# Dealing a gated expert layer's work among the steps of a recurrence: order in a step, place of the silu, rule for a free bank

## The diff under test

- Within a step TensorE first takes the passes of chunks begun in an earlier step, then the down products, then the first passes of new chunks. Before, it took all passes and then, in the step's second half, the down products, which now stand in the first half.
- The silu stands in the step of its chunk's last pass where that step holds at most three of the chunk's passes, else one step later. Before, it always stood one step later. The multiplies follow it.
- `deal` counts the fixed passes of every stage in each step, aims at 4.9 units a step, holds a step to 5 where it can, deals a down product whole, lets a unit of a begun chunk go ahead of a down product that doesn't fit, and starts a new chunk or a down product only when the bank or the hidden values are due.
- `plan` places the multiplies and gathers by a count of VectorE's nanoseconds in each half step; a gather may move back by up to 7 steps.
- The places of the other stages in a window (`AT_IN1`, `AT_IN2`, `AT_FFN`) are new numbers.

```diff
--- before.py
+++ after.py
@@ -51,9 +51,19 @@
 
 
 
-ROOM = 5.2
-TAKEN = {8: 2, 10: 2.5, 11: 2, 15: 1.6, 21: 2, 23: 2.5, 24: 2, 27: 1.6, 36: 2, 39: 1.2, 43: 2, 46: 1.2}
-DVE_BUSY = (13, 15, 25, 27, 39, 51)
+MOST, ROOM = 5, 4.9
+VECTOR_FREE, VECTOR_FRONT, VECTOR_ROOM = 169, 245, 412
+PASSES = dict(turned=1.2, project_v=2, project_u=2, project_b=0.6, read_out=1.6, logits=0.5)
+VECTOR_NS = dict(stats_x=210, moments_x=110, normed=250, y=220, stats_y=210, moments_y=110, x=220, stats=210,
+                 moments=110, low=210, top_logit=90, total=90, inv_total=90, top_probs=90, top_index=180,
+                 inv_pair=80, inverse=160)
+MULTIPLY_NS, GATHER_NS = 200, 275
+REACH = 7
+EARLY = 3
 EPS = 1e-5
 GUARD = 1e-20
 X_SCALE = 16.0
@@ -83,25 +93,21 @@
 
 
 
-AT_IN1 = dict(stats_x=1, moments_x=2, normed=10, gate0=26, gate1=27,
-              inverse0=28, inverse1=36, inverse2=44, inverse3=45, inverse4=58, inverse5=62,
-              inverse6=66, inverse7=69,
-              rstd_y=3, rstd_x=6, biased=22, saved=40,
-              turned=17, project_v=21, project_u=23, project_b=23, y=20, affine=18, gate_tanh=24)
-AT_IN2 = dict(read_out=31, y=31, stats_y=32, moments_y=34, normed=40, gate0=51, inverse0=52, gate1=61,
-              inverse1=65, inverse2=74, inverse3=75, inverse4=80, inverse5=86, inverse6=90, inverse7=104,
-              biased=33, rstd_y=35,
-              turned=43, project_v=47, project_u=49, project_b=49, affine=44, gate_tanh=50)
+AT_IN1 = dict(stats_x=1, moments_x=6, rstd_y=7, rstd_x=9, normed=10, turned=12, affine=13, project_v=15, y=15,
+              project_b=17, project_u=17, biased=18, gate_tanh=18, gate0=20, inverse0=26, inverse1=29,
+              gate1=34, saved=40, inverse2=43, inverse3=44, inverse4=46, inverse5=49, inverse6=72, inverse7=83)
+AT_IN2 = dict(read_out=31, y=31, biased=33, stats_y=33, moments_y=34, rstd_y=35, normed=39, turned=41,
+              affine=42, project_v=44, project_b=46, project_u=46, gate_tanh=49, gate0=51, inverse0=52,
+              gate1=57, inverse1=57, inverse2=62, inverse3=69, inverse4=87, inverse5=98, inverse6=108,
+              inverse7=123)
 AT_JOIN = dict(read_out=55, x=55)
 AT_FFN = dict(
-    a=dict(stats=72, moments=76, normed=84, low=103, top_logit=99, total=108, inv_total=111,
-           top_probs=115, top_index=116, inv_pair=122,
-           rstd=77, exps=100, probs=112, pair=116, mix=123,
-           turned=87, logits=93, high=88, full=89, logits_copied=96),
-    b=dict(stats=56, moments=57, normed=70, low=79, top_logit=83, total=93, inv_total=94,
-           top_probs=98, top_index=100, inv_pair=107,
-           rstd=58, exps=84, probs=95, pair=99, mix=108,
-           turned=73, logits=79, high=74, full=75, logits_copied=82))
+    a=dict(stats=36, moments=39, rstd=40, normed=44, turned=52, high=61, full=71, logits=91, logits_copied=95,
+           low=101, top_logit=102, exps=103, total=111, inv_total=112, probs=113, top_probs=115, pair=116,
+           top_index=116, inv_pair=120, mix=121),
+    b=dict(stats=56, moments=58, rstd=59, normed=65, turned=67, high=68, full=70, logits=74, logits_copied=78,
+           low=79, top_logit=80, exps=81, total=89, inv_total=93, probs=94, top_probs=97, pair=98,
+           top_index=107, inv_pair=115, mix=116))
 
 IN1 = dict(
     dve=["stats_x", "moments_x", "normed", *(f"inverse{n}" for n in range(PIECES))],
@@ -314,46 +320,117 @@
 
             return SECOND_SPAN if n == 0 else SPAN
 
+        tables = (IN1, AT_IN1), (IN2, AT_IN2), (JOIN, AT_JOIN), (FFN_IN, AT_FFN["a"]), (FFN_IN, AT_FFN["b"])
+        taken = [0.0] * STEPS
+        vector = [[0, 0] for _ in range(STEPS)]
+        for stage_steps, at in tables:
+            for step, passes in PASSES.items():
+                if step in at:
+                    taken[at[step] // 2 % STEPS] += passes
+            for step in stage_steps["dve"] + (["low"] if "low" in at else []):
+                vector[at[step] // 2 % STEPS][at[step] % 2] += VECTOR_NS[step.rstrip("01234567")]
+        filled, made = {}, {}
+        def silu_slot(slots):
+            return max(slots) + (0 if slots.count(max(slots)) <= EARLY else 1)
         def deal(n):
 
             first, end = span_of(n)
-            room = [ROOM - TAKEN.get(slot % STEPS, 0) for slot in range(first, end + STEPS)]
+            room = [ROOM - taken[slot % STEPS] for slot in range(first, end + STEPS)]
             if n == 0:
                 room[:START - first] = [much + SECOND_ROOM for much in room[:START - first]]
             share = 10 * JOBS / sum(room[:end - first])
-            slots, slot, left = [], 0, room[0] * share
-            while len(slots) < 10 * (JOBS + BEHIND):
-                while left < 0.5:
-                    slot += 1
-                    left += room[slot] * share
-                slots.append(n * STEPS + first + slot)
-                left -= 1
-            return slots
+            todo = [(j, u) for j in range(JOBS + BEHIND) for u in range(10) if u not in (1, 3)]
+            dealt, slot, left, begun = {}, n * STEPS + first, room[0] * share, False
+            def size(unit):
+                return 2 if unit[1] < 4 else 1
+            def real(unit):
+                return unit[0] >= BEHIND if unit[1] < 4 else unit[0] < JOBS
+            def free(unit):
+                if n < 1 or not real(unit) or unit[1] in range(5, 10):
+                    return True
+                chunk = n * JOBS + unit[0] - (2 if unit[1] == 4 else BEHIND)
+                return chunk not in made or slot >= made[chunk] + (2 if begun else 3)
+            def fits(unit):
+                return slot < START or not real(unit) or filled.get(slot, taken[slot % STEPS]) + size(unit) <= MOST
+            while todo:
+                product = next((unit for unit in todo if unit[1] > 3), todo[0])
+                if free(todo[0]) and left >= size(todo[0]) - 0.5 and (fits(todo[0]) or left > 4):
+                    unit = todo.pop(0)
+                elif left >= 0.5 and todo[0][1] < 4 and product[1] > 3 and fits(product) and free(product):
+                    unit = product
+                    todo.remove(unit)
+                else:
+                    slot, begun = slot + 1, False
+                    left += room[slot - n * STEPS - first] * share
+                    continue
+                if real(unit):
+                    filled[slot] = filled.get(slot, taken[slot % STEPS]) + size(unit)
+                    begun = True
+                    if unit[1] == 9:
+                        made[n * JOBS + unit[0]] = silu_slot([dealt.get((unit[0], u), slot) for u in range(4, 10)])
+                dealt[unit] = slot
+                left -= size(unit)
+            return dealt
 
         def plan():
 
             products, silus, multiplies = {}, {}, {h: {} for h in "ab"}
             downs, gathers = {h: {} for h in "ab"}, {h: {} for h in "ab"}
             units = {n: deal(n) for n in range(-1, TILES + 3)}
-            busy = {units[n][10 * j + 9] + 1 for n in units for j in range(JOBS)}
+            busy = {}
+            def over(slot, half=0, more=0):
+                work = busy.get(slot, vector[slot % STEPS])
+                front, rest = work[0] + (0 if half else more), work[1] + (more if half else 0)
+                return max(0, max(VECTOR_FREE, front) + rest - VECTOR_ROOM, front - VECTOR_FRONT)
+            def put(places, ns):
+                slot, half = min(places, key=lambda place: over(*place, ns) - over(place[0]))
+                busy.setdefault(slot, list(vector[slot % STEPS]))[half] += ns
+                return 2 * slot + half
             for n, slots in units.items():
                 for j in range(JOBS):
                     for p in range(6):
-                        products.setdefault(slots[10 * j + 4 + p], {}).setdefault((n, j), []).append(p)
-                    made = slots[10 * j + 9] + 1
-                    silus.setdefault(2 * made, []).append((n, j))
-                    down = dict(a=slots[10 * (j + BEHIND)], b=slots[10 * (j + BEHIND) + 2])
+                        products.setdefault(slots[j, 4 + p], {}).setdefault((n, j), []).append(p)
+                    at = silu_slot([slots[j, 4 + p] for p in range(6)])
+                    silus.setdefault(2 * at, []).append((n, j))
                     for m, h in enumerate("ab"):
-                        multiplies[h].setdefault(2 * made + 1 + m, []).append((n, j))
-                        downs[h].setdefault(2 * down[h] + 1, []).append((n, j))
-                    if j % CHUNKS == CHUNKS - 1:
-                        slot = down["b"]
-                        for h in "ab":
-                            slot += 1
-                            while 3 <= n <= TILES + 1 and (slot in busy or slot % STEPS in DVE_BUSY):
-                                slot += 1
-                            busy.add(slot)
-                            gathers[h].setdefault(2 * slot + 1, []).append((n, j))
```

(26 more changed lines are left out.)

## What the kernel has to compute

```python
x = L0_attn_x                                   # 2 sequences x 1024 tokens x 128, f32
x = x + 0.5 * ffn(layernorm(x))
x = x + rnn(layernorm(x))                       # two recurrent layers
x = x + 0.5 * ffn(layernorm(x))

# one recurrent layer, 1024 steps one after the other
def step(h, uv_t):
    u_t, v_t = uv_t
    gate = sigmoid(u_t)
    cand = tanh(v_t + h @ W_h.T + b_h)
    h_new = gate * cand + (1.0 - gate) * h
    return h_new, h_new @ W_out.T + b_out

# ffn: one shared expert and 8 routed ones (top 2, computed densely and weighted), 352 hidden units each
def _ffn(x, gw, uw, dw):
    return silu(x @ gw.T) * (x @ uw.T) @ dw.T
```

## The kernel as it stood

| | before |
|---|---|
| median of 3 runs | 958.25 us (957.58 to 958.72) |
| the profiled execution's own time | 957.81 us |
| its span | 956.0 us |
| TensorE matmul busy | 905.3 us (95%) |
| VectorE busy | 797.5 us (83%) |
| ScalarE busy | 499.0 us (52%) |
| GpSimd busy | 245.3 us (26%) |
| mean granted clock of TensorE | 0.994 |

### Profiler output for the unedited kernel

One profiled execution on the slowest core, in us unless ns is written; L12 is line 12 of the kernel. 1 busy time (PEld: TensorE's weight loads), 2 busy tenths in 40 slices (PEclk: granted clock), 3 DMA queues, 4 the chain that ended last, 5 costly groups with the idle time before them and its releaser, 6 DMA issues.

```text
span 956.0 us, 35313 instructions
## 1 busy us (share of the span) xinstructions
PE 905.3 (95%) x11742; PEld 752.2 (79%) x11742; DVE 797.5 (83%) x5026; ACT 499.0 (52%) x2898; POOL 245.3 (26%) x630
## 2 busy tenths in 40 slices
PE   5779999999999999999999999999999999999987
PEld 5567778888888888888888888888888878887776
DVE  5577778889899989899999999898989898876654
ACT  5323446465555556565656565555555554544333
POOL 4232121413132322323141413132322311111110
PEclk9899999999999999999999999999999999999999
DMA  7000000000000000000000000000000000000000
GB/s 224 29 2 4 3 5 2 5 2 3 9 2 8 3 8 3 8 3 8 3 8 3 8 3 3 7 3 8 3 8 3 5 3 5 3 5 1 4 2 7
DMA packets 12582, 10.16 MB, mean 11 GB/s; under 512 B 2064, under 2 KB 11632, under 8 KB 12400
## 3 DMA queue, kind: packets, MB, share of 16 engines
q1 hardware_dynamic: 12400, 7.89, 2.9%
HBM read 6.84 MB, written 1.05 MB: 8 GB/s over the span
## 4 chain that ended last, share of the span: by engine, by line
PE 79%; DVE 9%; issue 5%; ACT 4%; DMA 1%; SPq 1%; POOL 0%; DVEq 0%
PE gu L1056 33%; PE zb L1102 23%; PE dn L1080 21%; DVE hist L929 5%; ACT feed L713 3%; DVE hidden L881 1%; DVE feed L960 1%; PE zb L983 1%; PE zb L986 1%; PE zb L1004 1%; DMA w<-expert_up 1%; DMA out<-acc_b 1%; ACT silu L719 0%; DVE acc_a L899 0%; DVE acc_b L899 0%
## 5 line engine op out<-in xcount | busy, mean ns | idle before, releaser
L713 ACT ACTIVATE feed<-zb 128x4 f32<-128x4 f32 x2048 | 286.7, 178 | 410.4 <-PE zb L1102 405.4
L1056 PE MATMUL gu<-xs,w_hi 128*128 128x256 f16 (+3 forms) x2160 | 423.3, 269 | 13.0 <-DVE hidden L881 7.1
L929 DVE TENSOR_TENSOR_SCAN hist<-coef,feed 128x24 f16<-128x24 f32 x2048 | 322.6, 195 | 79.0 <-ACT feed L713 47.1
L1102 PEld LDWEIGHTS zb<-hist,wh_hi 128*128 128x128 f16 x4096 | 257.8, 96 | 144.3 <-DVE hist L929 101.6
L1102 PE MATMUL zb<-hist,wh_hi 128*128 128x2 f16 x4096 | 341.3, 170 | 22.8 <-DVE hist L929 14.3
L1080 PE MATMUL dn<-wd,hidden 128*128 128x128 f32 (+1 forms) x1974 | 358.4, 283 | 0.3
L1056 PE MATMUL gu<-xs,w_lo 128*128 128x256 f16 (+3 forms) x1080 | 287.4, 269 | 0.0
L1080 PEld LDWEIGHTS dn<-wd,hidden 128*128 128x128 f32 (+1 forms) x1974 | 280.0, 191 | 5.6 <-DVE hidden L881 0.7
L1102 PE MATMUL zb<-hist,wh_lo 128*128 128x2 f16 x2048 | 272.2, 164 | 0.0
L881 DVE SCALAR_TENSOR_TENSOR hidden<-gu,silu 128x128 f32<-128x128 f32 (+1 forms) x864 | 236.6, 274 | 18.9 <-ACT silu L719 17.4
L960 DVE TENSOR_TENSOR feed<-hist 128x16 f32<-128x16 f16 (+1 forms) x1099 | 200.4, 182 | 39.9 <-DVE hist L929 0.9
(11 more groups left out here) (128 smaller groups left out, 563.2 us busy)
## 6 DMA issues: line engine op xcount, KB each, us to landing
w<-expert_gate SPq DMA_DIRECT2D x3, 352.0 KB, 6.5
w<-expert_up SPq DMA_DIRECT2D x3, 352.0 KB, 6.9
x<-x SPq DMA_DIRECT2D x32, 32.0 KB, 2.1
wd<-expert_down SPq DMA_DIRECT2D x4, 256.0 KB, 6.8
out<-acc_b SPq DMA_DIRECT2D x32, 32.0 KB, 1.8
wd<-expert_down SPq DMA_DIRECT2D x2, 192.0 KB, 7.5
w<-expert_gate SPq DMA_DIRECT2D x2, 176.0 KB, 7.0
w<-expert_up SPq DMA_DIRECT2D x2, 176.0 KB, 6.4
```

The lines of the kernel that those rows point to most:

```text
L713: act.activation(c_slots, z.unsqueeze(2).to_broadcast([P, SEQS, 2]), ACT.Tanh, scale=1.0 / Z_SCALE).then_inc(c_ready[l], 1)
L929: dve.tensor_tensor_scan(out=hist[:, place(g, l):place(g, l) + STATE], data0=at_step(coef[l][d % 2], t), data1=feed[g % 2][:, l].rearrange ...
L1056: mm = pe.matmul(dst, part[g][:, r], src[:, low, c], start=(g == 0 and p == 0), stop=(p == last), skip_group_check=True)
L1102: mm = pe.matmul(z, wh16[w][:, l, :], hist[:, place(g - 1, l) + slot:place(g - 1, l) + STATE:SLOTS], start=False, stop=(n == 2), skip_grou ...
```

## Forecast, written ahead of the run

A step was bound by the longer of the recurrent round (0.75 us) and TensorE's queue; evening TensorE's load takes 0.80 to 0.768 us, 1,015 x 0.032 = 32 us off 958, so 926 us, between 900 and 950.

## On the chip

The edit saved 0.95% of the run time.

The changed kernel takes 949.29 us (median of 4 runs, 948.60 to 949.64) against 958.49 us before (four runs beside them): a ratio of 0.9905, 95% interval 0.9888 to 0.9922. That is 9.2 us faster. The profiled execution's span is 947.9 us. One run of all that follow, of the kernel with two parts put back, took 3,887 us and is left out of its median.

What follows compares the result with a forecast made beforehand.

Steps and rivals of the forecast that it cites:

- The sum: Steps between 100 and 912 us: about 1,015 steps x 0.032 us = 32 us, nothing for start and tail, giving 926 us.
- The round of the recurrence: One recurrent step's small products on TensorE, tanh, scan, products again: 0.75 us, one of two bounds on a step.
- About a third of the steps are too light for TensorE and the others too heavy: TensorE's load between 200 and 800 us: uneven, at least 0.72 us a step; evening it brings 0.80 toward 0.75 us.
- The step of 1.00 us: Step from 512.25 to 513.25 us: TensorE's queue, four gate or up products and one down behind its recurrent products.
- a wait of 59 us in 239 steps: TensorE's weight loads waiting for the scan, 200 to 800 us, some 750 steps; subtracted from 600 us to get TensorE's work.
- The rival that was named: Silu or its multiply delays next tanh or feed 0.05 us in 27 of 64 steps: 979 us; slower had chance 0.11.
- The cap of five passes: TensorE's steps held to five passes, to win the unevenness: from 0.80 toward 0.75 us a step, taken as 0.768.

## Looking back

### Why the prediction was wrong

The direction was right, the size was not: 926 us was forecast (900 to 950), 949.3 measured, just inside the upper bound of the range but with under a third of the forecast gain of 32 us. The sum took 0.032 us off each step; 0.012 came off.

- **The round of the recurrence (small products, tanh, scan, products again), 0.75 us: right.** Steps bottom out at 742 ns in both kernels. 379 of 761 steps between 190 and 800 us were within 38 ns of that before, 435 of 772 after.
- **"About a third of the steps are too light for TensorE and the others too heavy": this is the step that failed.** The forecast put all that a step takes beyond the round down to TensorE's uneven load. In the kernel before, a mean step took 58.8 ns more than the fastest. Of these, 41.4 are scans that began late in VectorE's queue; what TensorE can have made late is at most 21 (tanhs 17.3, the next weight load 4). No wait of VectorE that the profile before lists from 200 to 800 us was ended by TensorE. Leaving out a fifth of TensorE's expert units in the kernel before gained 4.3 us; a step made shorter by all of that work, 0.093 us, would have brought it down to the round, some 50 us. The step of 1.00 us that was read as TensorE's own work was VectorE's. Its rows in the trace before, and the next recurrent weight load on TensorE:

```profile
512.39 0.18 DVE L960 TENSOR_TENSOR feed<-hist 128x16 f32<-128x16 f16 x1
512.78 0.29 DVE L881 SCALAR_TENSOR_TENSOR hidden<-gu,silu 128x128 f32<-128x128 f32 x1 [0.20 <-issue]
512.99 0.29 DVE L929 TENSOR_TENSOR_SCAN hist<-coef,feed 128x24 f16<-128x24 f32 x2
```

```profile
513.24 0.10 PEld L1102 LDWEIGHTS zb<-hist,wh_hi 128*128 128x128 f16 x1 [0.18 <-DVE hist L929]
```

  VectorE stood idle for 0.20 us with nothing to wait for in the profile, the multiply began late, and the scan behind it began at 512.99, 0.30 us after its tanh (512.51 to 512.69). TensorE's passes only filled the time; its weight load then waited 0.18 us for that scan. In general, the next recurrent weight load came 52 to 53 ns after the end of the first scan in the middle 80% of the steps: TensorE was there in time. The forecast counted a wait of 59 us in 239 steps as all the time TensorE had to spare; that view counts only idle time, and a chain of waits that runs over TensorE's rows in a busy step doesn't prove that these set it.
- **What bounds the kernel, and what gained:** mostly VectorE's queue, then what comes before the tanh. VectorE and ScalarE take their instructions in order, so whatever stands before the scan or the tanh there makes the step longer. Measured against the fastest step, scans before started 41.4 ns late in the mean and tanhs 17.3. The main cause of the 9.2 us gained is, by the traces, that the new dealing and placing took gathers and reciprocals out of the way of the scan (together 21 ns a step before, 6 after), so that scans are 31.9 ns late and tanhs 13.9. That gathers in VectorE's queue cost time is shown: shortening them by 118 ns each in the kernel before, a cut in VectorE's work alone, gained 9.7 us. That their new placing by itself brought the gain is not shown: with both the order within a step and the place of the silu put back, the rest of the change took 982.4 us, slower than the kernel before.
- **What kept the gain at 9 us:** multiplies, moved to the step in which their silu is made, now stand before late scans for some 10 ns a step apart from VectorE's stalls, and the stage `y` behind such a multiply for 4.5. These two eat most of what gathers and reciprocals gave. They can't simply be moved: half a step later they met the reciprocals, and the kernel took 959.5 us. The new order within a step costs too: with the old one put back the kernel took 944.3 us, 5.0 us less, and tanhs were late by 6.5 ns a step instead of 13.9, as the recurrent products and a transposition no longer stand behind other work.
- **The rival that was named, an early silu or its multiply that holds up tanh or feed, 979 us: half right.** The multiplies do wait. But with the silu alone put back to a step later the kernel took 967.1 us, 18 us more, and with the old places of the stages alone 969.0, while the early silu alone in the kernel before took 972.0. Of the mixtures tried, early silu and new places gain only together; apart, each is slower than the kernel before. Which of the single moves of a stage matters most was not tried, nor the new dealing or the new places alone in the kernel before.
- **The cap of five passes: done, and worth less than forecast.** A unit is one pass of gate or up, or half a down product. In the trace before, 80 of the 640 steps from 192 to 831 hold six units, and the tanh behind such a step came 75 ns late in the mean: some 9 of the 17.3 ns a step by which tanhs were late, and the part of the forecast's mechanism that was there. After, no step holds six. But tanhs are late by 13.9 all the same, for with the new order those behind a step of five units come 24 ns late (10 with the old order put back). What the cap gains alone was not run.

The Trainium skill, "Perfetto Trace Analysis", section "Identifying the Most-Contended Engine", says that matmul busy time is not a good measure of how near TensorE is to its limit, and to judge it by its share of the peak arithmetic and by weight-load busy time. This case agrees as far as weight loads go: before, matmuls were busy 95% of the span, weight loads 79%, and VectorE 83%, so with weight loads in place of matmuls VectorE stood first, and less work on VectorE gained more than less work on TensorE (9.7 us and 4.3).

### What to carry to other kernels

Where a short recurrence runs under filler work, cut a step into the pieces of its loop (products, tanh, scan) and ask for each step which piece began late and what stood before it in that engine's queue; a chain that lies on the busiest engine doesn't name the limit. When placements are tuned together, undo parts in pairs: here the new order within a step was worth 15 us with one place of the silu and cost 5 with the other. Before building on one long step, see whether it repeats in the next window; the one chosen here was a stall that did not.

### What the runs showed of the hardware

- VectorE stalls. In both kernels some 30 steps from 190 to 800 us (27 before, 32 after) were over 120 ns longer than the same step of other windows, many of them the very same steps (265, 318, 353, 370, 389), often 17 or 18 steps apart, with VectorE idle for 0.2 to 0.3 us and "issue" as the releaser. They cost 10 ns a step in each, a fifth of what a step after still takes beyond the 742 ns of the fastest, and the new placing of work did not lessen them. They go by the place in the instruction stream: counted along VectorE's own queue, semaphore instructions included, all 22 idle stretches of over 0.15 us with "issue" as the releaser from 100 us on, in each of the two traces, end at instruction 63 or 64 of a run of 128. That VectorE waits there for its next instructions is a guess that no run tests.
- The clock fell behind a short idle time. In the profile with the third passes left out, the first gather of a sum on VectorE waited 0.90 us for a store of the result, and TensorE's matmuls stood still for 1.00 us behind the scan:

```profile
494.88 0.29 DVE L899 SCALAR_TENSOR_TENSOR acc_b<-dn,x 128x128 f32<-128x128 f32 x1 [0.90 <-DMA out<-acc_b]
495.35 0.18 PE L1102 MATMUL zb<-hist,wh_hi 128*128 128x2 f16 x1 [1.00 <-DVE hist L929]
```

  Matmuls were busy 0.81 of the 2 us from 493.5 to 495.5. From 495.5 to 505.7 us the granted clock was 0.50, the lower of its two levels (1.2 instead of 2.4 GHz), and then 1.00 again. The 64 steps that run through it (560 to 623) took 0.855 us each, the same steps of the kernel before 0.806: some 3 us of that kernel's time. Its five runs had mean clocks of 0.976 to 0.984, the kernel before 0.991 to 0.995. That the lesser work brought this about is likely, but not shown.
- A gather of 16 columns instead of 128 took 232 ns instead of 350: 118 ns for 112 columns, so most of the rest is paid per instruction. The Trainium skill, "VectorE: DVE Perf Modes", section "The TRN2 errata — SBUF-src ops pay a fixed extra latency per instruction", gives VectorE one cycle of 0.96 GHz a column above a fixed part: by estimate 117 ns for the 112 columns, and the trace agrees. The fixed part in its table, 120 cycles for a source in PSUM or 125 ns, does not: at that rate a column, 215 of the 232 ns here are left.
